# Twelve batches in the gather ring instead of four, weighed in few large beats

**Trace summary.** The page is one execution under the profiler, slowest core; times in us unless marked ns, Lnnn a source line. Parts: engine busy times, 40 slices in busy tenths (PEclk is TensorE's granted clock), DMA queues, the critical chain, the costliest instruction groups (busy, mean ns, idle before and its releaser), DMA issues. The chain is left out here.

```text
span 2859.4 us, 35968 instructions
## 1 busy us (share of the span) xinstructions
PE 1811.0 (63%) x13318; PEld 1422.2 (50%) x13318; DVE 1420.5 (50%) x3621; ACT 678.5 (24%) x1460; POOL 1130.9 (40%) x1157
## 2 busy tenths in 40 slices
PE   2777661675477377764576558533659678564678
PEld 1766441455366355644566556533559543353434
DVE  3344247426513922369449764100565679366554
ACT  2222132222213122332130003100300157243322
POOL 3110001476777677747756885776010000000000
PEclk9666665655555565555555555555579669755579
DMA  5100000111122121111211111121000000100000
GB/s 195 65 29 1 8 1 12 35 52 40 51 54 53 40 54 52 50 30 47 77 40 32 42 44 41 53 53 50 1 1 1 1 0 1 36 1 1 1 0 4
DMA packets 42303, 96.51 MB, mean 34 GB/s; under 512 B 20206, under 2 KB 22958, under 8 KB 40729
## 3 DMA queue, kind: packets, MB, share of 16 engines
q0 software_dynamic: 33280, 68.22, 9.1%
q1 hardware_dynamic: 5432, 23.82, 2.3%
q10 hardware_dynamic: 3425, 2.27, 0.3%
HBM read 93.97 MB, written 0.27 MB: 33 GB/s over the span
## 5 line engine op out<-in xcount | busy, mean ns | idle before, releaser
L325 POOL DMA_INDIRECT beside_got<-in_f_table,beside_idxT x1040 | 1054.7, 1014 | 610.2 <-issue 307.8
L336 PE MATMUL beside_sums<-beside_spread,beside_got 128*128 128x8 f32 x2080 | 449.5, 349 | 372.1 <-DMA beside_got<-in_f_table,beside_idxT 293.7
L336 PEld LDWEIGHTS beside_sums<-beside_spread,beside_got 128*128 128x128 f32 x2080 | 437.7, 314 | 395.0 <-issue 384.3
L344 ACT COPY beside_f_kv<-beside_sums 128x40 f32<-128x40 f32 x208 | 40.7, 196 | 795.8 <-PE beside_sums L336 795.8
L1451 PE MATMUL f_edges_c<-f_edges_hot 128*104 128x260 bf16 x960 | 112.2, 281 | 30.9 <-DVE f_edges_hot L1501 30.6
L604 DVE TENSOR_TENSOR f_z<-f_s,tower_causal 65x520 f32<-65x520 f32 x16 | 11.1, 695 | 242.6 <-PE f_s L475 242.6
L1451 PEld LDWEIGHTS f_edges_c<-f_edges_hot 128*104 128x104 bf16 x960 | 110.6, 130 | 32.6 <-DVE f_edges_hot L1501 31.4
L1928 PE MATMUL tok_c<-tok_pt,tok_xt 128*128 128x32 f32 x512 | 107.6, 393 | 10.1 <-ACT tok_pt L1967 10.1
L1928 PEld LDWEIGHTS tok_c<-tok_pt,tok_xt 128*128 128x128 f32 x512 | 106.5, 323 | 12.1 <-ACT tok_pt L1967 12.1
L1169 DVE TENSOR_TENSOR f_hist_hot_hi<-f_hist_digits,beside_digit 128x1518 bf16<-128x1518 bf16 x45 | 78.1, 1735 | 41.1 <-PE f_hist_h L1130 41.1
L1869 POOL COPY tok_xr<-images 128x512 f32<-128x512 f32 x56 | 42.5, 808 | 140.3 <-PE tok_s L1912 139.9
(11 more groups left out here) (504 smaller groups left out, 3667.4 us busy)
## 6 DMA issues: line engine op xcount, KB each, us to landing
beside_got<-in_f_table,beside_idxT POOLq DMA_INDIRECT x1040
images<-in_x SPq DMA_DIRECT2D x8, 2048.0 KB
w_f_w<-in_f_w SPq DMA_DIRECT2D x1, 1536.0 KB
beside_src<-in_f_src SPq DMA_DIRECT2D x1, 1024.0 KB
beside_dst<-in_f_dst SPq DMA_DIRECT2D x1, 1024.0 KB
w_tok_wv<-in_tok_wv SPq DMA_DIRECT2D x1, 512.0 KB
w_a_wkv<-in_a_wkv ACTq DMA_DIRECT2D x1, 512.0 KB
w_f_keys<-in_f_keys ACTq DMA_DIRECT2D x1, 512.0 KB, 3.2
```

The source lines that it names most:

```text
L325: pool.indirect_dma_start(out=self.got[:, n % RING * BT + k, :], out_offset=None, in_=self.table, in_offset=bass.IndirectOffsetOnAxis(ap=s ...
L336: mm = self.nc.tensor.matmul(self.sums[:, k * 8:(k + 1) * 8], self.got[:, n % RING * BT + k, :], self.spread[:, (n * BT + k) % (SLOTS * TP ...
L344: self.nc.scalar.copy(self.kv[:, :, n * BT:(n + 1) * BT], self.sums[:, 0:BT * 8].rearrange("p (n h) -> p h n", h=8)).then_inc(self.saved, 1)
```

**Timings so far.**

| what | value |
|---|---|
| time, median of 3 | 2856.94 us |
| profiled execution, its own time | 2861.09 us |
| its span | 2859.4 us |
| TensorE busy | 1811.0 us (63%) |
| DVE busy | 1420.5 us (50%) |
| ScalarE busy | 678.5 us (24%) |
| GpSimd busy | 1130.9 us (40%) |
| mean granted clock of TensorE | 0.621 of full speed |

**Reference program.**

```python
def _pk(x, Wq_pk, pk_keys):
    q = (x @ Wq_pk).reshape(b, n, P, HEADS, DIM_KEY).transpose(2, 0, 1, 3, 4)
    sim = jnp.einsum('pbnhd,pkhd->pbnhk', q, pk_keys)
    scores, idx = jax.lax.top_k(sim, PK_TOPK)
    ...
    final_scores, pk_idx = jax.lax.top_k(score, FINAL_TOPK)
    final_indices = jnp.take_along_axis(index, pk_idx, axis=-1)
    final_scores = jax.nn.softmax(final_scores, axis=-1)
    return (final_scores, final_indices)
    b, n, d = x.shape
    q = (x @ Wq).reshape(b, n, HEADS, DIM) * DIM ** (-0.5)
    kv_scores, indices = _pk(x, Wq_pk, pk_keys)
    offsets = jnp.arange(HEADS, dtype=indices.dtype) * NUM_KV
    ind = indices + offsets[None, None, :, None]
    k = jnp.einsum('bnhk,bnhkd->bnhd', kv_scores, keys_table[ind])
    v = jnp.einsum('bnhk,bnhkd->bnhd', kv_scores, values_table[ind])
    sim = jnp.einsum('bihd,bjhd->bhij', q, k)
    neg = -jnp.finfo(sim.dtype).max
    causal = jnp.tril(jnp.ones((n, n), dtype=bool))
    sim = jnp.where(causal, sim, neg)
    attn = jax.nn.softmax(sim, axis=-1)
    out = jnp.einsum('bhij,bjhd->bhid', attn, v)
    out = out.transpose(0, 2, 1, 3).reshape(b, n, HEADS * DIM)
    return out @ Wo
```

**Modification.** The ring holds twelve batches instead of four. `weigh` takes a number of batches as one beat: it waits once for the sums of the beat before to be saved, writes the batches side by side into `sums` (40 columns each), and `keep_kv` copies a whole beat at once. The beats are set anew: up to 6, 2 and 4 batches a tile in key finding instead of 7 single ones; (0, 3, 0, 3) images in the linear attention instead of (2, 2, 2, 3); (0, 3, 0, 0) in the first row attention instead of (2, 1, 1, 1); (0, 0, 4, 0) in both attentions behind key finding instead of (1, 1, 1, 1); two experts of four instead of all four; five batches every eighth step of the histogram instead of three single ones in five steps. The single batches in the norms and in the gates stay.

```diff
--- before.py
+++ after.py
@@ -279,7 +279,7 @@
 GT = GROUP * N
 BT = 5
 GB = GT // BT
-RING = 4
+RING = 12
 TP = 116
 TILES = tuple((lo, min(lo + TP, T)) for lo in range(0, T, TP))
 SLOTS = 5
@@ -300,6 +300,7 @@
         self.weighed, self.saved = nc.alloc_semaphore("keys_weighed"), nc.alloc_semaphore("keys_kv_saved")
         self.index_ready, self.spread_ready = nc.alloc_semaphore("keys_index_ready"), nc.alloc_semaphore("keys_spread_ready")
         self.n_weighed = self.n_saved = 0
+        self.beats, self.beats_saved = [], 0
         self.batches = 0
 
     def tiles_of(self, n):
@@ -326,23 +327,30 @@
                                         in_offset=bass.IndirectOffsetOnAxis(ap=self.idxT[:, t:t + 1], axis=0)).then_inc(self.gathered[n % RING], 16)
 
     def weigh(self, pe, count):
-        for _ in range(min(count, self.batches - self.n_weighed)):
+
+        count = min(count, self.batches - self.n_weighed)
+        for j in range(count):
             n = self.n_weighed
             pe.wait_ge(self.spread_ready, self.tiles_of(n))
-            if n:
-                pe.wait_ge(self.saved, n)
+            if j == 0 and self.beats:
+                pe.wait_ge(self.saved, len(self.beats))
             pe.wait_ge(self.gathered[n % RING], (n // RING + 1) * 16 * BT)
             for k in range(BT):
-                mm = self.nc.tensor.matmul(self.sums[:, k * 8:(k + 1) * 8], self.got[:, n % RING * BT + k, :], self.spread[:, (n * BT + k) % (SLOTS * TP), :], start=True, stop=True)
+                mm = self.nc.tensor.matmul(self.sums[:, (j * BT + k) * 8:(j * BT + k + 1) * 8], self.got[:, n % RING * BT + k, :],
+                                           self.spread[:, (n * BT + k) % (SLOTS * TP), :], start=True, stop=True)
             mm.then_inc(self.weighed, 1)
             self.n_weighed += 1
-
-    def keep_kv(self, act, count):
-        for _ in range(min(count, self.batches - self.n_saved)):
-            n = self.n_saved
-            act.wait_ge(self.weighed, n + 1)
-            self.nc.scalar.copy(self.kv[:, :, n * BT:(n + 1) * BT], self.sums[:, 0:BT * 8].rearrange("p (n h) -> p h n", h=8)).then_inc(self.saved, 1)
-            self.n_saved += 1
+        if count:
+            self.beats.append(count)
+
+    def keep_kv(self, act):
+
+        if self.beats_saved < len(self.beats):
+            n, count = self.n_saved, self.beats[self.beats_saved]
+            act.wait_ge(self.weighed, n + count)
+            self.nc.scalar.copy(self.kv[:, :, n * BT:(n + count) * BT], self.sums[:, 0:count * BT * 8].rearrange("p (n h) -> p h n", h=8)).then_inc(self.saved, 1)
+            self.n_saved += count
+            self.beats_saved += 1
 
     def left(self, groups):
         return groups * GB - self.n_saved
@@ -355,11 +363,13 @@
 
         @on(nc.tensor)
         def _(pe):
-            keys.weigh(pe, count)
+            for _ in range(count):
+                keys.weigh(pe, 1)
 
         @on(nc.scalar)
         def _(act):
-            keys.keep_kv(act, count)
+            for _ in range(count):
+                keys.keep_kv(act)
 
 
 def norm_group(nc, tag, src, dst, c, ones, eps_col, keys, low=None, eps=1e-5):
@@ -385,7 +395,7 @@
             nc.scalar.activation(sq[:, 0:1], eps_col[:, :], ACT.Sqrt).then_inc(s["std"], 1)
             act.wait_ge(s["var"], 1)
             nc.scalar.activation(std[:, :], var_ps[:, 0:W], ACT.Sqrt, bias=eps_col[:, 0:1]).then_inc(s["std"], 1)
-            keys.keep_kv(act, 1)
+            keys.keep_kv(act)
 
         @on(nc.vector)
         def _(dve):
@@ -518,7 +528,7 @@
                 if m + 3 < I:
                     make(m + 3)
                 sum_v(m)
-                if keys_of:
+                if keys_of and beats[m]:
                     keys_of.weigh(pe, beats[m])
                 project(m)
 
@@ -579,8 +589,8 @@
                 if m + 3 < I:
                     act.wait_ge(s["summed_v"], m + 1)
                     take_v(m + 3)
-                if keys_of:
-                    keys_of.keep_kv(act, beats[m])
+                if keys_of and beats[m]:
+                    keys_of.keep_kv(act)
 
         @on(nc.vector)
         def _(dve):
@@ -728,7 +738,8 @@
                 if m + 1 < I:
                     make_q(m + 1, 1 - u)
                 finish(m, u)
-                keys_of.weigh(pe, beats[m])
+                if beats[m]:
+                    keys_of.weigh(pe, beats[m])
 
         @on(nc.scalar)
         def _(act):
@@ -818,7 +830,7 @@
 
         @on(nc.scalar)
         def _(act):
-            keys_of.keep_kv(act, 1)
+            keys_of.keep_kv(act)
             act.wait_ge(s["shifted"], 1)
             nc.scalar.activation(g[:, :, :], g[:, :, :], ACT.Exp).then_inc(s["exped"], 1)
             act.wait_ge(s["shifted"], 2)
@@ -903,7 +915,8 @@
                         pe.wait_ge(s["weighted"], m - 2)
                     nc.tensor.matmul(pw[m % 2][0:n2[m], 0:GT], pick[:, m - 1, 0:n2[m]], mine(wT), start=True, stop=True).then_inc(s["weight"], 1)
                     last(m - 1)
-                keys_of.weigh(pe, min(m, 1))
+                if m in (2, 4):
+                    keys_of.weigh(pe, 1)
             last(M - 1)
 
         @on(nc.scalar)
@@ -917,7 +930,8 @@
                 if m >= 3:
                     act.wait_ge(s["weighted"], m - 2)
                 nc.scalar.activation(h2[0:n2[m], m % 2, :], p2[m % 2][0:n2[m], 0:GT], ACT.Relu, bias=b2[m]).then_inc(s["second_saved"], 1)
-                keys_of.keep_kv(act, min(m, 1))
+                if m in (2, 4):
+                    keys_of.keep_kv(act)
 
         @on(nc.vector)
         def _(dve):
@@ -987,7 +1001,8 @@
                 if i + 1 < I:
                     pe.wait_ge(s["sim_saved"], i + 1)
                     score(i + 1)
-                of.weigh(pe, 7)
+                for count in (6, 2, 4):
+                    of.weigh(pe, count)
                 assert of.n_weighed >= of.slot(tiles[i])[1]
                 turn(i)
 
@@ -1030,10 +1045,11 @@
             for i in range(I):
                 if i + 1 < I:
                     save_sim(i + 1)
+                of.keep_kv(act)
                 widen(i)
-                of.keep_kv(act, 5)
+                of.keep_kv(act)
                 soften(i)
-                of.keep_kv(act, 2)
+                of.keep_kv(act)
                 take(i)
 
         @on(nc.vector)
@@ -1129,13 +1145,15 @@
                 for i in range(LC):
                     mm = M(psH, hot_hi[:, k % 2, i, :], hot_lo[:, k % 2, i, :], start=False, stop=False, skip_group_check=True)
                 mm.then_inc(s["hot_used"], 1)
-                keys_of.weigh(pe, 1 - k % 5 % 2)
+                if k % 8 == 7:
+                    keys_of.weigh(pe, 5)
             M(psH, zero, zero[:, 0:LOW], start=False, stop=True).then_inc(s["hist"], 1)
 
         @on(nc.scalar)
         def _(act):
             for k in range(steps):
-                keys_of.keep_kv(act, 1 - k % 5 % 2)
+                if k % 8 == 7:
+                    keys_of.keep_kv(act)
 
         @on(nc.vector)
         def _(dve):
@@ -2192,14 +2210,14 @@
             def before_keys(g):
                 images = range(g * GROUP, (g + 1) * GROUP)
                 norm_group(nc, f"a0_ln{g}", h, x, g, ones, eps_col, keys)
-                linear_group(nc, f"a0_{g}", x_tall, h, wa["a0_wq"], wa["a0_wkv"], wa["a0_wo"], wa["a0_bo"][:, 0:1], dots, eps_col, images, (2, 2, 2, 3), keys)
+                linear_group(nc, f"a0_{g}", x_tall, h, wa["a0_wq"], wa["a0_wkv"], wa["a0_wo"], wa["a0_bo"][:, 0:1], dots, eps_col, images, (0, 3, 0, 3), keys)
                 norm_group(nc, f"f0_ln{g}", h, x, g, ones, eps_col, keys)
                 gates_group(nc, f"f0_top{g}", wT[0:E], ident, tri[:, :, :], g, x_tall, w["f0_gw"][:, :], w["f0_gb"][:, :], keys)
                 experts_group(nc, f"f0_{g}", x_tall, h, wT_tall, pick_tall, gated, g, keys, [w["f0_sW1"][:, :]] + each("f0_eW1"), [w["f0_sb"][0:D, 0:1]] + column("f0_eb1"),
                               [w["f0_sW2"][:, :]] + each("f0_eW2"), [w["f0_sb"][:, 1:2]] + column("f0_eb2"),
                               [w["f0_sW3"][:, :]] + each("f0_eW3"), w["f0_sb"][0:D, 2:3], w["f0_eb3"][:, :])
                 norm_group(nc, f"a1_ln{g}", h, x, g, ones, eps_col, keys, low=x_low)
-                attention_rows(nc, f"a1_{g}", x_tall, h, w["a1_wqk"], w["a1_wv"], w["a1_wo"], ident, images, a1_keys, (2, 1, 1, 1), keys, heads=8, hp=32, scale=32.0 ** -0.5,
+                attention_rows(nc, f"a1_{g}", x_tall, h, w["a1_wqk"], w["a1_wv"], w["a1_wo"], ident, images, a1_keys, (0, 3, 0, 0), keys, heads=8, hp=32, scale=32.0 ** -0.5,
                                bias=alibi[:, :, :].rearrange("n (b r) c -> n b r c", b=2), bo=w["a1_bo"][:, 0:1])
                 norm_group(nc, f"f1_ln{g}", h, x, g, ones, eps_col, keys, low=x_low)
 
@@ -2208,10 +2226,10 @@
 
             def after_keys(g):
                 images = range(g * GROUP, (g + 1) * GROUP)
```

(4 more changed lines are left out.)

**Effect.** Change in run time: -3.6%.

The changed kernel takes 2756.06 us (median of 4 runs, 2743.97 to 2759.6) against 2857.26 us for the kernel before in the same comparison: the ratio is 0.9638, 95% interval 0.9599 to 0.9676, 101 us less. (GpSimd's busy time counts its gathers: of its 1130.9 us before, 1054.7 are the 1040 indirect DMAs.)

A forecast was written before the change was run, and what follows sets the result against it. The prediction took GpSimd's stream of gathers as the bound. Two counts of the saving, 105 to 125 us and about 100 us, less perhaps 10 to 20 us for slower gathers, led to 100 us less: 2757 us, range 2715 to 2805.

The forecast's parts named there:

- The stream of gathers bounds the kernel: From 484.0 to 1994.8 us GpSimd's 1040 gathers bound the kernel: 1054.7 us work, 307.8 issue, 149.3 waiting on a full ring.
- the last catch-up: About 1810 to 1995 us, ahead of the last group: only gathers and their matmuls run; each microsecond saved shortens the kernel.
- second count: Ring waits over the whole stream: of 149.3 us about 50 come back, after the histogram; saved about 100 us.
- first count: Last catch-up: 24 batches left instead of 33, 12 already in the ring, 75 us of gathering stay; saved 105 to 125 us.
- Gathers beside a busy DVE: Key finding and histogram: gathers slow beside a busy DVE and more now run there, perhaps 10 to 20 us lost.
- Strongest way to the other side: Key finding: six of seven weighing tiles each stall DVE 25 us, some 150 us added against 100 saved; slower 0.04.
- Fewer copies and round trips: Between TensorE and ScalarE: unchanged matmul work, but fewer copies and round trips give a few microseconds back.

**Why the prediction was right.**

**The main cause.** The kernel's end is set by one queue: GpSimd issues 1040 gathers one after another, and while the ring of gathered batches is full it stands still. The deeper ring cut these waits from 149.3 to 43.8 us, and the kernel by 101 us; twelve places instead of four and nothing else left 4.9 us of them and took 135 us off. Eight traces, split in the same four parts (us):

| kernel | first gather | own | ring waits | last gather to end | span |
|---|---|---|---|---|---|
| before | 484.0 | 1361.5 | 149.3 | 864.6 | 2859.4 |
| the change | 483.5 | 1367.0 | 43.8 | 862.0 | 2756.3 |
| ring of twelve alone, old places | 484.2 | 1375.3 | 4.9 | 862.3 | 2726.7 |
| change with single batches | 489.9 | 1370.6 | 58.1 | 865.2 | 2783.8 |
| change with a ring of four | 483.5 | 1349.0 | 254.8 | 863.9 | 2951.2 |
| change with a ring of eight | 483.5 | 1360.7 | 123.3 | 863.7 | 2831.2 |
| change, old places outside key finding | 492.9 | 1364.9 | 39.0 | 862.6 | 2759.4 |
| change, 7 batches a tile in key finding | 477.1 | 1362.0 | 121.2 | 864.7 | 2825.0 |

Own is the last gather's start minus the first's minus the ring's waits, so each row adds up by its making. What the traces show is how little the rest moves: the ring's waits spread over 250 us, what follows the last gather over 3 us, and what the gathers take by themselves over 26. That last part falls as the waits grow, so from the row with the least waits to the row with the most, 250 us of waits made the span 224.5 us longer, some 0.9 for each. For the change itself, 105.5 us less of waits, 5.5 more of own, 0.5 of an earlier start and 2.6 less behind the stream make 103.1 us of span.

**"The stream of gathers bounds the kernel, and only the last catch-up turns that into time."** Right, and more generally than I said. The prediction was that gathers still left at the last catch-up, where nothing else runs, turn every microsecond of the stream into one of the kernel. In the change all of the gain is in that catch-up: it went from 192.5 to 94.0 us and starts at the same time (1807.5 and 1805.5). With the ring of twelve alone it was still 167 us, while the phases ahead of it ended 105 us earlier, at 1702 us. It is the same gain, taken elsewhere. As long as gathers are left at the end, it does not matter whether the time is lost in the phases or in the catch-up.

**"12 batches to gather in the catch-up, 75 us; saved 105 to 125 us there; by the ring's waits, some 50 us stay, saved 100 us."** The prediction counted twice. The second count was the good one in its sum: 43.8 us stayed. Its place was half luck: it put the 50 us behind the histogram, and there the trace has 21.9 us; another 10.9 us were waited at 1223 us, ahead of the last key finding, and 7.4 us before and at the start of the second. In the first count, 72 gathers (14.4 batches) were left and not 12 batches, since the ring had not filled again behind a wait of 19.09 us in the last attention ahead of it; the catch-up saved 98.5 us where this count gives some 117 (192.5 less 75). The 10 to 20 us that the prediction held against it for slower gathers did not come either, and the two errors nearly cancel.

**"Gathers beside a busy DVE cost 10 to 20 us more."** Mis-sized: GpSimd's busy time on gathers went from 1054.7 to 1056.5 us, by 1.8 us. More gathers did run there, as foreseen: 284 instead of 222 in the three key findings and 129 instead of 125 in the histogram. But in key finding the extra time does not grow with their number. Above 0.944 us each, the median, they took 18 us before, 16 us in the change and 18 us with the ring alone, where only 207 ran there. The extra hangs on a few DVE operations a tile, whose number did not change: 17, 20 and 21 of those gathers took over 1.1 us. In the histogram a gather takes 1.30 to 1.35 us instead of 0.94 us, in step with DVE's bfloat16 operations; on the timeline of the changed kernel:

```profile
1545.54 1.30 POOL L326 DMA_INDIRECT beside_got<-in_f_table,beside_idxT  x1 [0.30 <-issue]
1545.94 1.72 DVE L1187 TENSOR_TENSOR f_hist_hot_hi<-f_hist_digits,beside_digit 128x1518 bf16<-128x1518 bf16 x1
...
1547.14 1.35 POOL L326 DMA_INDIRECT beside_got<-in_f_table,beside_idxT  x1 [0.30 <-issue]
...
1547.59 1.68 DVE L1187 TENSOR_TENSOR f_hist_hot_lo<-f_hist_digits,beside_digit 128x1472 bf16<-128x1472 bf16 x1
```

With the ring of twelve alone GpSimd was busy with gathers for 1064.5 us, 10 us more than before. That is neither key finding nor the histogram, where fewer ran (309 for 347), but the layers between them. The Trainium skill, "DMA: Bandwidth & Descriptors", section "SWDGE vs HWDGE vs iDMA", states that GpSimd writes the descriptors of such DMAs into SBUF itself, and that DVE locks it out during some of its modes. The longer gathers agree with that, but no run here shows the lock itself.

**"Strongest way to the other side: DVE stalls behind beats of six in key finding, 150 us."** The stalls exist and were no cost in the sum. Against the kernel before, key finding grew by 1, 23.5 and 13.5 us, and the layers between got shorter by as much, since key finding had weighed for them; that is what this argument left out. Against the ring of twelve alone the change's key findings are 98.5 us longer, its histogram 35.5, and its last catch-up starts 103.5 us later (1805.5 for 1702 us), but its last gather starts only 30 us later: waiting for gathers in key finding is mostly a part of the time that the stream takes anyway. It is not free in every plan. With 12 batches a tile and the old places elsewhere two key findings took 123 and 143.5 us, 105 more than with the ring alone, and the 130th batch was still gathered 2 us from where it was there; but the later phases then met a full ring, and the kernel took 2759.0 us for 2728.8, 9 us of which are a later start of the stream.

**"Fewer copies and round trips give a few microseconds back."** With the places of the change and each batch copied by itself the kernel took 2776.7 us (ratio 0.9687 against 0.9638 for the change, overlapping intervals) with 14 us more of ring waits. So 92 copies in place of 208 are worth some 14 us by these figures, and it is open whether that is real.

**What I had not seen.** The ring is the gain; the new places (where TensorE weighs, and how many batches at each) take part of it away. With a ring of twelve and nothing else the kernel took 2728.8 us (ratio 0.9515, interval 0.9478 to 0.9552), faster than the change (0.9638, 0.9599 to 0.9676). The ring's waits are then 4.9 us: small beats everywhere never let twelve places fill, while the change has one beat an attention. The new places in a ring of four took 2949.3 us, 85 us more than the kernel before. So of the 101 us, the deeper ring gives 135 and the new plan of beats takes 30 to 35 away, which the two traces show as 39 us more of ring waits and 8 us less of the gathers' own time. The split goes for this order: with the new plan in place first, it costs 85 us and the ring gives 185 to 195. With twelve places, the old places outside key finding took 2728.8 us with 7 batches a tile in key finding and 2759.0 with 12; the new ones took 2835.5 with 7 and 2756.1 with 12 (the kernel before took 2855 to 2864 beside them). The many batches a tile only repair what few beats elsewhere cost. My two sums came to the right total with the ring and the plan taken together, and never asked what each was worth.

**What to carry to other kernels.**

When one engine feeds a ring for the whole kernel, write the end as its start, its own work and its waits for a free place; only edits that move one of the three count, and busy shares or waits of the consumers say little. Size the ring by the longest time between two places at which the consumer frees something, and space those places evenly: here many small visits with a deep ring beat few large ones (2728.8 us against 2756.1). Consuming early is no gain in itself: what matters is whether the ring fills later, and work used up early can be missing there.

**What the hardware showed that was not expected.**

A gather of 64 KB (128 rows of 512 bytes) costs GpSimd 0.94 us and 0.30 us between two of them, so the queue moves one in 1.25 us, 52 GB/s, with the DMA engines 20% busy. From issue to landing it takes 2.4 us at least and 2.5 us in the median. The Trainium skill, "DMA: Bandwidth & Descriptors", section "Anatomy of one DMA — SWDGE (gpsimd) path", gives about 2.0 us plus bytes over 436 GB/s, which would be 2.15 us as an estimate for 64 KB; the trace's 2.4 to 2.5 us is a little above it and decides. In the last catch-up the queue never stood still, so the bound there is neither the latency nor the bandwidth, but the time that GpSimd needs for each instruction.

Single gathers took up to 3.2 us in some kernels, in the histogram and in key finding, against 2.4 us at most in others. Eight in all the traces took over 2.5 us, each beside a DVE operation that writes 1472 to 4096 bfloat16 elements a partition; why the longest differ is open.
